# One-hot compares that take their column numbers from PSUM, in a graph network kernel

## What was changed

The column numbers 0 to 127 are copied once into the last 128 columns of the three PSUM banks 1, 6 and 7, and each compare reads them from the bank of the sum that was added just before it, rather than from SBUF. A sum fills only the first 257 or 258 columns of its bank of 512. The sum that next uses a bank from which a compare reads now waits until that compare is done. The first sums wait until all eight one-hots are there.

```diff
+        iota_at = {b: ps[b][:, 512 - P:512] for b in NARROW}
+
-        def onehots(n):
+        def onehots(n, bank):
 
             b, c = n % OHS, n % TE
-            vec.tensor_tensor(oh_all[:, b:b + 4, :], iota.unsqueeze(1).broadcast_to(four),
+            vec.tensor_tensor(oh_all[:, b:b + 4, :], iota_at[bank].unsqueeze(1).broadcast_to(four),
                               loc[n // TE][:, c:c + 4].unsqueeze(2).broadcast_to(four),
                               ALU.is_equal).then_inc(s_oh, 1)
...
             if n % 4 == 0:
-                e.wait_ge(s_oh, n // 4 + 1)
+                e.wait_ge(s_oh, max(n // 4 + 1, OHS // 4))
+            k = user[n]
+            if k is not None and k % 4 == 3:
+                e.wait_ge(s_oh, min((k + OHS - 3) // 4 + 1, 2 * TE // 4))
...
                 if n % 4 == 3 and n + OHS - 3 < 2 * TE:
-                    onehots(n + OHS - 3)
+                    onehots(n + OHS - 3, sum_bank(n))
...
+                for b in NARROW:
+                    V.mark(vec.tensor_copy(iota_at[b], iota))
+                V.join()
                 e.wait_ge(s_pj, SLOTS)
                 for n in range(0, OHS, 4):
-                    onehots(n)
+                    onehots(n, NARROW[0])
```

## The computation

```python
def _typed_pass(feat, W, bias, src_idx, dst_idx, etypes, norm_per_edge, n):
    proj = jnp.einsum('ni,rio->rno', feat, W)          # 16 projections of every node
    m = proj[etypes, src_idx] + bias                   # one row of 256 for each edge
    m = m * norm_per_edge[:, None]
    return segment_sum(m, dst_idx, num_segments=n)
...
m_forward  = _typed_pass(feat, Wf, forward_bias,  src, dst, etypes, norm_f, n)
m_backward = _typed_pass(feat, Wb, backward_bias, dst, src, etypes, norm_b, n)
return s + m_forward + m_backward                      # s: the self-loop product
```

## Where the time went without the edit

| | |
|---|---|
| time, median of 3 runs | 2059.49 us (2058.22 to 2063.22) |
| the profiled execution: its own time | 2060.01 us |
| the profiled execution: its span | 2058.2 us |
| mean granted TensorE clock | 0.976 |
| TensorE matmuls busy | 1943.7 us, 94% of the span |
| VectorE (DVE) busy | 1216.6 us, 59% |
| GpSimd (POOL) busy | 997.6 us, 48% |
| ScalarE (ACT) busy | 680.2 us, 33% |

### One profiled run, no edit

The page is one execution under the profiler, slowest core; times in us unless marked ns, Lnnn a source line. Parts: engine busy times, 40 slices in busy tenths (PEclk is TensorE's granted clock), DMA queues, the critical chain, the costliest instruction groups (busy, mean ns, idle before and its releaser), DMA issues.

```text
span 2058.2 us, 28547 instructions
## 1 busy us (share of the span) xinstructions
PE 1943.7 (94%) x8235; PEld 1335.0 (65%) x8235; DVE 1216.6 (59%) x2692; ACT 680.2 (33%) x1470; POOL 997.6 (48%) x967
## 2 busy tenths in 40 slices
PE   7999999999999999999999889999999499999998
PEld 3446544455555555554555566888888488888897
DVE  4999991068888886555787668555558711111111
ACT  2332333333333333333433222222223722222243
POOL 0000001067777777776667777777762024333332
PEclk9999999999999999999999899999997699999999
DMA  8432235466666666666655454333332754544573
GB/s 294 156 143 98 108 153 225 178 191 198 195 197 198 192 192 190 210 200 194 214 159 174 145 159 137 103 101 102 99 90 83 268 164 113 129 112 123 131 197 74
DMA packets 135875, 328.74 MB, mean 160 GB/s; under 512 B 24592, under 2 KB 66864, under 8 KB 134448
## 3 DMA queue, kind: packets, MB, share of 16 engines
q1 hardware_dynamic: 81744, 201.34, 26.9%
q0 software_dynamic: 50688, 123.79, 23.5%
q10 hardware_dynamic: 3296, 1.80, 0.3%
HBM read 198.13 MB, written 128.71 MB: 159 GB/s over the span
## 4 chain that ended last, share of the span: by engine, by line
PE 79%; DVE 7%; DMA 6%; issue 3%; POOL 3%; ACT 1%; DVEq 1%; ACTq 0%; POOLq 0%
PE bank L696 27%; PE bank L789 11%; PE bank L2046 10%; PE bank L2057 9%; PE bank L1975 4%; PE bank L1966 4%; POOL arena L755 3%; PE bank L603 3%; DMA arena<-table_bwd,arena 3%; DMA arena<-table_fwd,arena 2%; DVE arena L854 1%; PE bank L785 1%; PE bank L1876 1%; DVE arena L415 1%; PE bank L786 1%
## 5 line engine op out<-in xcount | busy, mean ns | idle before, releaser
L696 PE MATMUL bank<-arena,work 128*128 128x512 f32 x1600 | 734.8, 596 | 4.2 <-ACT arena L689 1.8
L854 DVE TENSOR_TENSOR arena<-arena,bank 128x257 f32 x880 | 369.7, 420 | 208.1 <-PE bank L789 136.9
L755 POOL DMA_INDIRECT arena<-table_fwd,arena x416 | 424.7, 1021 | 132.9 <-issue 95.7
L755 POOL DMA_INDIRECT arena<-table_bwd,arena x416 | 410.9, 988 | 155.2 <-issue 83.7
L696 PEld LDWEIGHTS bank<-arena,work 128*128 128x128 f32 x1600 | 292.8, 190 | 277.1 <-issue 264.1
L789 PE MATMUL bank<-arena,onehot 128*128 x1344 | 398.0, 392 | 23.6 <-DMA arena<-table_bwd,arena 14.0
L689 ACT ACTIVATE arena<-bank 128x512 f32<-128x512 f32 x400 | 238.1, 595 | 413.8 <-PE bank L696 409.3
L789 PEld LDWEIGHTS bank<-arena,onehot 128*128 128x128 f32 x1344 | 233.7, 192 | 102.1 <-issue 80.2
L1790 ACT ACTIVATE arena<-bank,work 128x256 f32<-128x256 f32 (+1 forms) x280 | 120.6, 431 | 285.5 <-PE bank L2046 278.8
L1582 DVE TENSOR_TENSOR xn<-bank,work 128x256 f32<-128x256 f32 x56 | 23.8, 425 | 321.5 <-PE bank L2057 321.5
L1106 POOL DMA_INDIRECT out<-xn,work x56 | 89.5, 1598 | 249.9 <-DVE xn L199 182.5
(11 more groups left out here) (330 smaller groups left out, 1940.5 us busy)
## 6 DMA issues: line engine op xcount, KB each, us to landing
table_fwd<-arena SPq DMA_DIRECT2D x100, 512.0 KB, 2.6
table_bwd<-arena SPq DMA_DIRECT2D x100, 512.0 KB, 3.2
arena<-in_W SPq DMA_DIRECT2D x35, 1024.0 KB, 5.7
arena<-in_W SPq DMA_DIRECT2D x2, 4096.0 KB, 14.6
arena<-table_fwd,arena POOLq DMA_INDIRECT x416, 3.1
arena<-table_bwd,arena POOLq DMA_INDIRECT x416, 2.8
work<-x_transposed SPq DMA_DIRECT2D x50, 128.0 KB, 3.4
mix_rows<-arena SPq DMA_DIRECT2D x25, 256.0 KB, 2.7
```

The source lines that it names most:

```text
L696: last = pe.matmul(ps[4 + s % 2][:, :], xT[t % 2][:, k * P:(k + 1) * P], ar(W_off[d] + k * 4096 + c * 512, 512), start=(k == 0), stop=(k = ...
L755: e.indirect_dma_start(msg[m % RING][:, 0:C], None, table[d], bass.IndirectOffsetOnAxis(ap=idx[d][:, j:j + 1], axis=0)).then_inc(s_ga[m % ...
L854: vec.tensor_tensor(to, to, ps[sum_bank(n)][:, 0:W], ALU.add).then_inc(s_ac, 1)
```

## Forecast, written ahead of the run

Between 414 and 1565 us TensorE and GpSimd's 832 gathers were taken as nearly full. About 12 us gained from shorter gathers, less about 4 us for waits, gave 8 us faster: 2051 us, range 2037 to 2064.

## Timing with the edit

Run time went down by 0.53%.

The kernel after takes 2049.03 us (median of 4 runs, 2048.20 to 2049.76); the kernel before took 2061.24 us beside it (4 runs, 2058.22 to 2063.22). The ratio is 0.9947, with a 95% interval of 0.9928 to 0.9966: about 11 us faster, between 7 and 15. The profiled execution took 2049.76 us (before: 2060.01), with a span of 2047.9 us against 2058.2.

The account below looks back on a forecast made before the run.

Parts of the forecast that it names:

- A compare would still take its 0.68 us: VectorE's compare: its duration stays 0.68 us, as the add's 0.42 us for 257 columns is in proportion to 512.
- VectorE's operations with two SBUF inputs hold GpSimd back, those with a PSUM input do not: GpSimd's gathers: 0.95 us beside an add with one PSUM source, 1.15 us when begun while an SBUF compare runs.
- The compares cause 10 us of the forward gathers' stretch and 9 us of the backward ones': Gathers against 0.945 us: of 32 us stretch forward and 18 us backward, compares cause an estimated 10 and 9 us.
- Of these 19 us about 12 reach the end: Of 19 us of gather stretch from compares, about 12 shorten the kernel, as the backward stage closes bound by TensorE.
- Much of TensorE's idle time is gathers that come late: Between 414 and 1565 us: TensorE, busy 261 of 276 and 201 of 224 us, idles much for late gathers.
- The waits cost about 4 us: Every fourth sum waits for an add, then a compare; banks are usually reused over 1 us later: about 4 us off.
- The strongest way to the other side: Forward stage: VectorE lags, half of some 100 compare waits stop TensorE 0.4 us, 20 us in all; 2067 us; slower by over 0.3%: 0.15.

## Looking back

### Why the prediction was right

The main cause of the measured gain: compares with both inputs in SBUF had been holding up GpSimd's gathers, and with one input in PSUM they no longer do. GpSimd won 20.2 us over its 832 gathers, and half of that reached the end: about 11 us (ratio 0.9947), where the prediction said 8. With everything of the change but the PSUM source, the kernel took 2059.6 us against 2058.7 before; and with the PSUM source kept and GpSimd's time taken away again by 98 memsets between gathers (about 0.21 us each, 20 us in all), nearly all of the gain was gone too (ratio 0.9991, 0.9980 to 1.0002).

- A compare would still take its 0.68 us. Right: 684 ns after, 686 before. The reason that the prediction gave does not hold, however: it called the add's 0.42 us for 257 columns proportional to the compare's 512, and that would be 0.84 us, not 0.68.
- VectorE's operations with two SBUF inputs hold GpSimd back, those with a PSUM input do not. Right, and sharper than said. Of the backward gathers in the trace before, 43 began 0.1 to 0.5 us after a compare had started. They ended on average 0.82 us after that compare's end, whenever in it they had begun, and lost 10.9 us in all against a plain gather of 0.946 us (mean delays of 0.13 to 0.40 us, the longer the earlier in the compare they began). The 29 that began up to 0.3 us before a compare started were not delayed at all. After the change, 31 backward gathers began 0.1 to 0.5 us into a compare, and none was delayed measurably. The Trainium skill, page "SBUF — State Buffer", section "Who interferes with whom", says that a VectorE instruction with two SBUF inputs contends with a GpSimd instruction that reads SBUF, and one with at most one SBUF input (outside the 2-port perf modes) does not. The trace agrees: 1.15 us for a gather begun inside an SBUF compare, 0.95 us for one inside a PSUM compare.
- The compares cause 10 us of the forward gathers' stretch and 9 us of the backward ones'. Near, but the prediction derived neither number, so that they came out is in part luck. In the trace before, the gathers that began under a compare lost some 12 us forward and 11 us backward, a little more than estimated. Of the 12 us forward only 7.7 were won in the trace after: there the low halves (two SBUF inputs as well) and the half-precision operations that sort the edges held gathers up for some 5 us more than before, and the gathers still take 1003 ns against 946 for a plain one. One pair of traces is a rough measure of this. In the five kernels whose forward compares read PSUM, the mean forward gather took 993 to 1003 ns, in the three others 1019 to 1023; backward it is 955 to 963 against 980 to 988. That is about 10 us in each direction.
- Of these 19 us about 12 reach the end. Right in size. From the waits without the PSUM source (ratio 1.0009) to the whole change (0.9947) is 0.62%, some 12.7 us, for a loss that the two profiles put at 16.7 us of GpSimd (16 and 24 ns for each of 416 gathers). Against the kernel before it is 11 us for 20 us. With 20 us given back to GpSimd as memsets, the ratio is 0.44% above that of the change, 9 us. That is roughly half a microsecond for each one of GpSimd's, and the page shows where much of the rest went: GpSimd's idle time before gathers grew by 8.3 us (132.9 and 155.2 us before, 133.5 and 162.9 after), mostly in waits for TensorE to finish with a buffer of the ring (242 such waits before, 289 after). So the prediction's reason, a backward stage that closes bound by TensorE, names a part of it: from 1400 to 1555 us, where the sums come to their end, TensorE is busy for 153.9 of 155 us before and 153.4 after.
- Much of TensorE's idle time is gathers that come late. Only a part shows so: TensorE was idle for 57 us between 414 and 1565 us before, and the profile puts 14.3 us of it to gathers that had not landed and 9.1 us to low halves, which are themselves made from gathered rows.
- The waits cost about 4 us. Probably too much, though in the right direction. With the added waits and without the PSUM source the kernel lost 0.09%, 1.9 us, and the interval (-0.4 to 4.1 us) reaches from nothing to the 4 us predicted. TensorE stood 7.8 us before compares in that trace, but a wait on the compare partly replaces one that would have come next: the waits on the add before it went from 12.9 to 8.3 us.
- The strongest way to the other side was a VectorE that lags, so that the waits cost 20 us. This did not come about: nine waits on a compare stopped TensorE, rather than about fifty.

What stays open is how the time would be without the added waits and with the compares on PSUM; that was not tried. The clock's part is also not measured exactly. It was at its lower level for 14 us after and 27 us before, between the first and the last sum; the trace with the waits but without the PSUM source had 14 us as well, and there the last sum still came 6.7 us later than after the change. The clock can therefore have a part in the 10 us between the two single traces, but it does not explain the gain.

### What to carry to other kernels

When GpSimd issues indirect gathers back to back, look at what VectorE does at the moment each gather begins. Here an operation with both inputs in SBUF delayed it by up to 0.5 us. A constant operand moved to spare columns of PSUM took that delay away at no cost to VectorE (684 ns against 686), for added waits that cost about 2 us, if anything. An engine that is busy for only 48% of the span can still set the pace of its stage: look at the gap between its instructions, not at its share. And a probe that loads an engine must be looked at in the timeline first, since a short instruction can vanish in a gap that is there anyway: 98 memsets of 0.14 us between gathers took no time from them.

### What the hardware showed beside this

A gather was held only at its start. Compares that began 0 to 0.3 us after a gather's start (29 of them, backward, before) added nothing to it, though they ran beside it for most of their 0.68 us. And all 83 backward gathers of that trace that took over 0.965 us ended 0.82 us, within 0.02, after the end of a VectorE operation that was running as they began: 45 times a compare, 38 times another operation with two SBUF inputs.

The 0.30 us between two gathers on GpSimd is not lost to other instructions: a memset of 0.14 us fitted in with no cost (1.24 us from gather to gather), while one of 0.36 us was followed by 0.16 us of its own, so 0.52 us lay between the gathers instead of 0.30. The timeline of the kernel with 98 such longer memsets:

```profile
1306.28 0.94 POOL L756 DMA_INDIRECT arena<-table_bwd,arena  x1 [0.30 <-issue]
1307.22 0.36 POOL L1078 MEMSET pace<- 128x288 f32 x1
1307.74 0.95 POOL L756 DMA_INDIRECT arena<-table_bwd,arena  x1 [0.16 <-issue]
```
